# Edge sums of a graph layer: two tables used in turn by half groups, and means that are transposed onto the product

## The chip, the cores and the metric

One core of a Trainium2 chip runs the kernel. The metric is device microseconds of one execution, the median of the runs. Engines are named as in the profile: PE is TensorE's matmul, PEld its weight load, DVE VectorE, ACT ScalarE, POOL GpSimd, SP SyncE.

## The reference

```python
h = jnp.maximum(_layernorm(x, axis=-1), 0.0)                # x: 100000 x 64, f32
sums = segment_sum(edge_attr, src, num_segments=N_NODES)    # 50000 edges, src unsorted
counts = segment_sum(ones(n_edges), src, num_segments=N_NODES)
v_e = sums / jnp.maximum(counts, 1.0)[:, None]
comb = concatenate([h, v_e, global_attr[batch]], axis=1)    # batch is all zeros
out = _batchnorm(relu(comb @ W1 + b1), g1, bt1)
out = _batchnorm(relu(out @ W2 + b2), g2, bt2)
out = _batchnorm(relu(out @ W3 + b3), g3, bt3)
return x + out
```

## The kernel before

The nodes are worked on in 98 chunks (97 of 1,024 nodes and a tail). The transposed activations of all nodes stay in one large tile `Z`; 28 late chunks are parked in DRAM for a while, since the edge work needs their columns of `Z` as scratch. The program has five stretches.

1. **Clearing and the first 16 chunks.** ACT issues 36 DMAs (`clear`, L887) that write a tile of zeros over the DRAM table `edge_sums`, 715 KB each: three ahead of each of the first four chunks, one ahead of each of the next twelve, three ahead of each of the first four edge steps. Meanwhile chunks of x are loaded (SP), normalised (DVE, ACT), transposed (PE, `turn`) and kept (`keep`).
2. **Edge groups.** The 50,000 edges are worked on in 49 groups of up to 1,024 (8 tiles of 128), each in two steps of four tiles (h = 0 and 1). DVE compares the source ids of the tiles (`same_node`, L508), which gives 0/1 selection matrices and counts; in step 0 four tiles, in step 1 all eight tiles against the second four, so that an edge of the second half also finds its partners in the first. PE sums the rows of equal nodes with these matrices in a high, a middle and a low bf16 part (`sums`, L1039, L1046, L1048) and multiplies by the W1 block (`products`, L1059, L1060). ACT copies the results to `rows` (`row`, L852). DVE works out where each row goes (`targets`): of equal edges only the last one seen keeps the node's row, the others go to spare rows, so that no row is named twice. POOL then issues eight accumulating indirect DMAs, one per tile of 128 edges (`scatter`, L457), into the table; between the fourth and the fifth, and after the eighth, it works out the low part for the group after the next (`low`, L442). In the same steps one chunk of x per step is normalised and transposed, as long as there are chunks.
   A group's scatter first waits for `rows_added`, which counts all additions of the group before, since two additions to one row must not overlap (L454). `row` waits for the same counter of two groups before, because `rows` has two buffers.
3. **Layer 1.** For each chunk SP loads the sums and counts (`load_sums`, L346, four slots); DVE takes max(count, 1) (`floor`, L703) and the reciprocal (`inverse`, L710); POOL multiplies (`means`, L483); PE transposes the means in four f32 transposes (`turn_means`, L1121) and multiplies the chunk by Wa (`product1`, L1113); ACT copies the transposed means to `Z` (`keep_means`, L956); DVE adds the product (`add`, L716); ACT applies bias and relu (`relu1`, L960); DVE takes the statistics (`see`, L722). SP also brings back the parked chunks (`unpark`).
4. **Layers 2 and 3** (L1165, L996, L722).
5. **Output**: transposed back, x added, stored.

Every engine's order is written out by hand; waits are on semaphores.

## Time and profile before

| | us |
|---|---|
| median of 3 runs | 1602.32 (1600.12 to 1603.12) |
| span of the profiled execution, first to last instruction | 1602.1 |
| groups 3 to 48, start of the first scatter to start of the last (45 periods) | 154.60 to 1007.76 |
| first load of layer 1 issued | 1038.50 |
| layers 2 and 3 and the output, from the first aggregate of statistics | 1226.45 to the end |

The profiled execution has no other time than its span; it lies 0.2 us from the median. The page gives busy time of each engine, the span in 40 slices, the DMA queues, the chain of work that ended last, and the costliest groups of instructions. In the lines of instructions a start and a duration in us come first; what stands in brackets is the idle time ahead and what ended it.

### The profile page before, as it was taken

Reading aid. Unit: us, or ns where it says so; the run is one execution under the profiler, and the core shown is the slowest. Engines: PE = TensorE matmul, PEld = TensorE weight load, DVE = VectorE, ACT = ScalarE, POOL = GpSimd, SP = SyncE. Lnnn points to the kernel's source line nnn. Section 1 sums busy time; section 2 is a strip of 40 time slices with the busy share of each in tenths; the row PEclk is TensorE's granted clock in tenths of the full one; section 3 lists DMA queues with packets and bytes.
Section 4 is the critical chain, followed back from the end, with each engine's and each line's share of the span. In section 5 each row is a group of like instructions: output and inputs, shape, how many; then the busy total and the mean of one; then the engine's idle time right before and its main releaser. Section 6 shows DMA issues by size and latency. Waiting matters only on the chain.

```text
span 1602.1 us, 25335 instructions
## 1 busy us (share of the span) xinstructions
PE 1079.3 (67%) x4573; PEld 670.2 (42%) x4621; DVE 1146.9 (72%) x3761; ACT 830.4 (52%) x1866; POOL 813.8 (51%) x640
## 2 busy tenths in 40 slices
PE   2576676666666666666666767088886998966665
PEld 1354454454444444444444544043333443433433
DVE  5788887877788778878876663089997776753333
ACT  7765565555555555556553221056664664644443
POOL 4047777777677677777767777655552000000000
PEclk9977777777777676778777665599998998975555
DMA  9964544544554455556554343277652000029988
GB/s 380 355 200 80 87 80 79 84 83 79 89 89 80 79 86 113 106 106 113 111 105 65 54 48 16 22 221 213 181 146 78 0 0 0 0 87 290 300 292 291
DMA packets 153980, 195.73 MB, mean 122 GB/s; under 512 B 79424, under 2 KB 80272, under 8 KB 153956
## 3 DMA queue, kind: packets, MB, share of 16 engines
q1 hardware_dynamic: 85668, 155.90, 32.1%
q0 software_dynamic: 63104, 13.23, 15.3%
q10 hardware_dynamic: 5184, 26.36, 4.0%
q14 instruction: 18, 0.15, 0.0%
q8 instruction: 6, 0.10, 0.0%
HBM read 123.16 MB, written 72.21 MB: 122 GB/s over the span
## 4 chain that ended last, share of the span: by engine, by line
POOL 30%; DMA 20%; issue 19%; PE 14%; DVE 9%; ACT 4%; DVEq 2%; SPq 1%; ACTq 1%; POOLq 0%
POOL edge_sums L457 27%; DMA edge_sums<-Z 13%; PE ps L1165 11%; DMA work<-in_x_dram 7%; DVE small L703 4%; POOL Z L442 2%; ACT Z L867 2%; DVE Z L812 1%; PE ps L1046 1%; SPq L389 1%; ACTq L890 1%; DVE Z L716 1%; DVE ps L722 1%; DVE Z L508 1%; DVE vec L765 1%
## 5 line engine op out<-in xcount | busy, mean ns | idle before, releaser
L457 POOL DMA_INDIRECT edge_sums<-Z x392 | 620.3, 1582 | 255.5 <-DMA edge_sums<-Z 123.2
L508 DVE TENSOR_SCALAR_CACHE_REDUCE Z<-Z 128x512 bf16<-128x512 int32 (+2 forms) x588 | 516.7, 886 | 7.5 <-PE ps L1048 7.3
L1046 PE MATMUL ps<-Z 128*66 128x512 bf16 (+2 forms) x588 | 176.7, 461 | 250.0 <-POOL Z L442 250.0
L722 DVE BATCH_NORM_STATS2 ps<-Z (+2 forms) x294 | 193.2, 689 | 50.9 <-ACT Z L996 50.9
L867 ACT ACTIVATE Z<-work,small 128x64 f32<-128x64 f32 (+1 forms) x654 | 226.3, 439 | 4.9 <-DVE small L621 4.9
L1046 PEld LDWEIGHTS ps<-Z 128*66 128x66 bf16 (+1 forms) x588 | 78.8, 149 | 335.9 <-POOL Z L442 267.4
L1059 PE MATMUL ps<-Z 128*128 128x66 f32 (+1 forms) x784 | 175.4, 311 | 16.6 <-ACT Z L845 16.2
L1039 PE MATMUL ps<-Z 128*128 128x512 bf16 (+4 forms) x540 | 153.9, 412 | 35.5 <-ACT Z L837 22.2
L1060 PE MATMUL ps<-Z 66*128 66x66 f32 (+1 forms) x784 | 175.5, 311 | 0.0
L1059 PEld LDWEIGHTS ps<-Z 128*128 128x128 f32 (+1 forms) x784 | 149.1, 229 | 41.8 <-issue 20.5
L540 DVE TENSOR_TENSOR Z<-Z 128x256 f32<-128x256 f32 (+1 forms) x98 | 41.5, 423 | 172.4 <-ACT Z L831 172.4
L852 ACT COPY Z<-ps 128x264 f32<-128x264 f32 (+1 forms) x98 | 36.8, 376 | 246.0 <-DMA edge_sums<-Z 224.9
L844 ACT COPY Z<-ps 128x512 f32<-128x512 f32 (+1 forms) x98 | 57.3, 585 | 205.2 <-PE ps L1048 205.2
L442 POOL TENSOR_TENSOR Z<-Z 128x256 bf16<-128x256 f32 (+1 forms) x98 | 125.6, 1282 | 66.9 <-ACT Z L837 66.9
L1183 PE MATMUL ps<-ident,work 128*128 128x128 f32 x391 | 106.1, 427 | 67.6 <-DVE Z L812 57.5
L996 ACT ACTIVATE Z<-ps,vec 128x1024 f32 (+1 forms) x100 | 109.1, 1093 | 70.0 <-PE ps L1165 70.0
L483 POOL TENSOR_TENSOR work<-work,small 128x512 f32<-128x512 f32 x98 | 101.9, 1040 | 84.9 <-DVE small L710 84.9
L812 DVE TENSOR_TENSOR Z<-ps,work 128x512 f32 (+1 forms) x97 | 67.0, 691 | 106.5 <-DMA work<-in_x_dram 95.6
L1060 PEld LDWEIGHTS ps<-Z 66*128 66x128 f32 (+1 forms) x784 | 142.9, 227 | 0.0
L1011 ACT ACTIVATE work<-Z,vec 128x512 f32 (+1 forms) x98 | 79.4, 812 | 91.3 <-PE ps L1183 90.4
L1069 PE MATMUL ps<-ident,Z 128*128 128x128 f32 x391 | 89.5, 373 | 46.4 <-ACT Z L867 46.4
L1121 PE MATMUL ps<-ident,work 128*128 128x128 f32 x391 | 64.6, 288 | 75.6 <-POOL work L483 75.6
(98 smaller groups left out, 1657.3 us busy)
## 6 DMA issues: line engine op xcount, KB each, us to landing
work<-in_x_dram SPq DMA_DIRECT2D x178, 256.0 KB, 3.1
edge_sums<-Z ACTq DMA_DIRECT2D x36, 715.0 KB, 10.4
work<-edge_sums SPq DMA_DIRECT2D x97, 260.0 KB, 2.7
out_dram<-Z SPq DMA_DIRECT2D x97, 256.0 KB, 3.0
Z<-in_src_dram SPq DMA_DIRECT2D x48, 512.0 KB
Z<-in_edge_attr_dram SPq DMA_DIRECT2D x48, 256.0 KB
parked<-Z SPq DMA_DIRECT2D x27, 256.0 KB, 2.1
Z<-parked SPq DMA_DIRECT2D x27, 256.0 KB, 2.7
```

The source lines that it names most:

```text
L442: nc.gpsimd.tensor_tensor(low_one[b][0:n, q, 0:D], rest[h][0:n, :].rearrange("p (j c) -> p j c", j=H), high_mid[b][0:n, q, D:P], ALU.subtr ...
L457: nc.gpsimd.indirect_dma_start(out=table, out_offset=bass.IndirectOffsetOnAxis(ap=target[b][0:n, j:j + 1], axis=0), in_=rows[b][0:n, j * L ...
L508: nc.vector.tensor_scalar(sel[h][0:n, j, first_col * n:H * n].rearrange("q (i p) -> q i p", p=n), cols[:, H * h + first_col:H * (h + 1), : ...
L722: nc.vector.bn_stats(ps[:, 6 + b, bass.ds(k * 6, 6)], zc(c, tail)).then_inc(seen_sem, 1)
L867: ins = nc.scalar.activation(h_tile[b][0:n, g * D:(g + 1) * D], tile[0:n, g * D:(g + 1) * D], ACT.Relu, bias=small[0:n, NSHIFT + b, g:g + ...
L996: nc.scalar.activation(d, s, ACT.Relu, bias=bias).then_inc(z_ready[layer], n)
L1039: nc.tensor.matmul(ps[:, h, q], high_mid[b][0:n, j, :], sel[h][0:n, j, q], start=(j == 0), stop=(j == last))
L1046: nc.tensor.matmul(lo[:, q], low_one[b][0:n, j, :], sel[h][0:n, j, q], start=(j == 0), stop=False)
L1059: nc.tensor.matmul(o, sums_hm[:, q], W1b_hm, start=True, stop=False)
L1060: ins = nc.tensor.matmul(o, sums_lo[0:LOW, q], W1b_lo[0:LOW, :], start=False, stop=True)
L1165: nc.tensor.matmul(ps[:, bank, 0:w], W[:, :], zc(c, tail), start=True, stop=True).then_inc(ready, 1)
L1183: ins = nc.tensor.transpose(ps[0:n, b, j * P:(j + 1) * P], wk(3 + b)[:, j * n:(j + 1) * n], ident[:, :])
```

## The change

- There are two DRAM tables. From group 3 on, the first half of each group is added to table 0 and the second half to table 1, and each half waits only for the same half of the group before. The first three groups add both halves to table 0, one half after the other, and group 3 waits until table 1 is cleared.
- The second half no longer looks for partners in the first: `same_node`, and both rows of matmuls of `sums`, go over four tiles in step 1 instead of eight.
- Table 0's 36 clears stand ahead of the first 16 chunks (3 each for four, then 2 each for twelve); table 1's 36 stand ahead of the first eight edge steps (5, 5, 5, 5, 4, 4, 4, 4). The zero tile has 1e-30 in the count's column, so that `floor` is not needed.
- The last group is filled up to 128 partitions with edges of group 47 that are sent to spare rows, where before it had 106 partitions.
- In layer 1 SP loads both tables' chunks, DVE adds them (`merge`), takes the reciprocal, POOL multiplies, and PE multiplies the means by the identity in four f32 matmuls that accumulate on the product in PSUM (`add_means`), where before it transposed them into other banks. `keep_means` and `add` are gone; `relu1` reads PSUM. The loads of a chunk wait for `a1_ready` of the chunk four before. The second table's chunks land in the last columns of `Z`, so five chunks are unparked late, in an order of their own.

```diff
-            return [(j, max(0, j - H * h)) for j in range(H * (h + 1))]
+            return [(H * h + t, t) for t in range(H)]
...
             def load_sums(c, r, free):
                 if free:
-                    sp.wait_ge(meansT_ready, c - 3)
+                    sp.wait_ge(a1_ready, c - 3)
-                sp.dma_start(wk(r)[0:n, 0:k * ROW], nodes_of(table, c, tail)).then_inc(sums_in[r], 16)
+                sp.dma_start(wk(r), nodes_of(tables[0], c)).then_inc(sums_in[r], 16)
+                sp.dma_start(second(r), nodes_of(tables[1], c)).then_inc(sums_in[r], 16)
...
+            def group(g, b, more=True):
                 pool.wait_ge(rows_ready, 2 * g + 2)
                 pool.wait_ge(target_ready, g + 1)
-                pool.wait_ge(rows_added, ADDED * g)
+                if isinstance(g, int) and g < BOTH:
+                    pool.wait_ge(half_added[1], HALF_ADDED * g)
+                    scatter(g, b, 0, 0)
+                    if more:
+                        low(g + 2, b, 0, True)
+                    pool.wait_ge(half_added[0], HALF_ADDED * (g + 1))
+                    scatter(g, b, 1, 0)
+                else:
+                    pool.wait_ge(half_added[0], HALF_ADDED * g)
+                    scatter(g, b, 0, 0)
+                    if more:
+                        low(g + 2, b, 0, True)
+                    pool.wait_ge(half_added[1], HALF_ADDED * g)
+                    scatter(g, b, 1, 1)
+                if more:
+                    low(g + 2, b, 1, True)
...
+            pool.wait_ge(half_added[1], HALF_ADDED * BOTH)
+            pool.wait_ge(table_zeroed[1], 16 * GRAINS)
...
+            def merge(c, r, use, late=None):
+                nc.vector.tensor_tensor(a[0:n, 0:k * ROW], a[0:n, 0:k * ROW], other[0:n, 0:k * ROW],
+                                        ALU.add).then_inc(merged, 1)
...
             def layer1(k, i, first=False, see_one=True):
                 c = 4 * k + i
+                merge(c, i, k)
+                if see_one:
+                    see(2 * k + (i - 3) // 2, (i - 3) % 2, z1_ready, z1_seen)
+                inverse(c, i, not first)
...
             def row(s, g, b, h, free):
                 act.wait_ge(y_ready, s + 1)
                 if free:
-                    act.wait_ge(rows_added, ADDED * (g - 1))
+                    act.wait_ge(half_added[h], HALF_ADDED * (g - 1))
...
+            for s in range(8):
+                clear(1, sum(LATER_CLEARS[:s]), LATER_CLEARS[s])
+                step(s // 4, s % 4, first=(s < 4))
...
+            def add_means(c, r, slot=None):
                 pe.wait_ge(means_ready, c + 1)
                 for j in range(q // 2):
-                    ins = nc.tensor.transpose(ps[:, 3 + b, j * n:(j + 1) * n], wk(r)[0:n, j * P:(j + 1) * P],
-                                              ident[0:n, 0:n])
-                ins.then_inc(meansT_ready, 1)
+                    ins = nc.tensor.matmul(ps[:, r, j * n:(j + 1) * n], tile[0:n, j * P:(j + 1) * P], ident[0:n, 0:n],
+                                           start=False, stop=(j == q // 2 - 1))
+                ins.then_inc(a1_ready, 1)
```

POOL in the loop over the edge groups, before: one group, up to the fifth addition (`edge_sums` is the table, `Z` holds the scratch tiles).

```order
L453 REGISTER_ALU [waits rows_ready]
L454 REGISTER_ALU [waits target_ready]
L457 DMA edge_sums<-Z 101376x65 [waits rows_added]
L457 DMA edge_sums<-Z 101376x65 x3
L439 ISA
L441 REGISTER_ALU [waits mid_ready]
L442 TENSOR_TENSOR Z<-Z 128x4x64 [waits summed]
L457 DMA edge_sums<-Z 101376x65 x4
```

The same place with the change (`edge_sums0` and `edge_sums1` are the two tables):

```order
L496 REGISTER_ALU [waits rows_ready]
L507 REGISTER_ALU [waits target_ready]
L488 DMA edge_sums0<-Z 101376x65 [waits half0_added]
L488 DMA edge_sums0<-Z 101376x65 x3
L474 ISA
L476 REGISTER_ALU [waits mid_ready]
L477 TENSOR_TENSOR Z<-Z 128x4x64 [waits summed]
L488 DMA edge_sums1<-Z 101376x65 [waits half1_added]
L488 DMA edge_sums1<-Z 101376x65 x3
```

The one wait ahead of eight additions has become two, each ahead of four additions and each for a half that was issued four additions earlier.

POOL in the first groups, with the change (no loop there):

```order
L488 DMA edge_sums0<-Z 101376x65 [waits half1_added,rows_ready,target_ready]
L488 DMA edge_sums0<-Z 101376x65 x3
L477 TENSOR_TENSOR Z<-Z 128x4x64 [waits summed,mid_ready]
L488 DMA edge_sums0<-Z 101376x65 [waits half0_added]
L488 DMA edge_sums0<-Z 101376x65 x3
L477 TENSOR_TENSOR Z<-Z 128x4x64 [waits summed,mid_ready]
L488 DMA edge_sums0<-Z 101376x65 [waits target_ready,half0_added,rows_ready,half1_added,table1_zeroed]
```

The fourth row waits for the half that was issued just ahead of it, into the same table; the last row is group 3's, which also waits for the second table to be cleared.

## Rows read from the trace of the kernel before

**Rows 1.** The page's chain that ended last: shares of the span by line.

```profile
POOL edge_sums L457 27%; DMA edge_sums<-Z 13%; PE ps L1165 11%; DMA work<-in_x_dram 7%; DVE small L703 4%; POOL Z L442 2%; ACT Z L867 2%; DVE Z L812 1%; PE ps L1046 1%; SPq L389 1%; ACTq L890 1%; DVE Z L716 1%; DVE ps L722 1%; DVE Z L508 1%; DVE vec L765 1%
```

**Rows 2.** Two stretches: length; busy PE, PEld, DVE, ACT, POOL; clock, DMA share, GB/s.

```profile
140.00:300.00 160.00, 103.05 (x539) 72.51 (x547) 132.46 (x532) 89.45 (x253) 118.88 (x86) 0.77 0.50 82
1060.00:1200.00 140.00, 114.69 (x455) 51.99 (x454) 140.00 (x305) 91.52 (x152) 79.23 (x76) 1.00 0.67 186
```

**Rows 3.** POOL in order of time, one group of edges.

```profile
403.36 1.55 POOL L457 DMA_INDIRECT edge_sums<-Z  x1 [3.38 <-DMA edge_sums<-Z]
...
408.94 1.55 POOL L457 DMA_INDIRECT edge_sums<-Z  x1 [0.30 <-ACT Z L837]
...
411.37 1.56 POOL L457 DMA_INDIRECT edge_sums<-Z  x1 [0.17 <-issue]
...
416.94 1.55 POOL L457 DMA_INDIRECT edge_sums<-Z  x1 [0.30 <-issue]
...
421.70 1.55 POOL L457 DMA_INDIRECT edge_sums<-Z  x1 [2.22 <-DMA edge_sums<-Z]
```

**Rows 4.** ACT in order of time, at the end of that group's additions.

```profile
420.94 0.38 ACT L852 COPY Z<-ps 128x264 f32<-128x264 f32 x1 [3.56 <-DMA edge_sums<-Z]
```

**Rows 5.** The scatter's group by line: count, busy us, mean ns, idle ahead, releasers.

```profile
L457 POOL DMA_INDIRECT edge_sums<-Z x392 | 620.3, 1582 | 255.5 <-DMA edge_sums<-Z 123.2 <-issue 121.8 <-ACT Z L852 6.6
```

**Rows 6.** POOL and SP in order of time: group 3's start, last group, layer 1's first loads.

```profile
154.60 1.55 POOL L457 DMA_INDIRECT edge_sums<-Z  x1 [3.03 <-DMA edge_sums<-Z]
...
1007.76 2.74 POOL L457 DMA_INDIRECT edge_sums<-Z  x1 [2.61 <-issue]
...
1032.23 2.72 POOL L457 DMA_INDIRECT edge_sums<-Z  x1 [0.30 <-issue]
1038.50 1.79 SPq L346 DMA_DIRECT2D work<-edge_sums  x4
```

**Rows 7.** The page's DMA queues: packets, MB, share of 16 engines.

```profile
q0 software_dynamic: 63104, 13.23, 15.3%
q10 hardware_dynamic: 5184, 26.36, 4.0%
```

**Rows 8.** The clears' DMA queue from 0 to 60 us: packets, MB, share of 16 engines.

```profile
q10 hardware_dynamic: 3328, 16.97, 68.9%
```

**Rows 9.** All engines in order of time in layer 1, one chunk.

```profile
1150.00 0.66 PE L1121 MATMUL ps<-ident,work 128*128 128x128 f32 x4 [0.33 <-POOL work L483]
...
1150.49 0.18 DVE L710 RECIPROCAL small<-small 128x8 f32<-128x8 f32 x1
1150.49 1.02 PE L1113 MATMUL ps<-Z,Wa 128*128 x2
1150.59 0.63 DVE L716 TENSOR_TENSOR Z<-ps,Z 128x512 f32 x1
1150.75 1.04 POOL L483 TENSOR_TENSOR work<-work,small 128x512 f32<-128x512 f32 x1 [0.80 <-DVE small L710]
...
1151.15 0.67 DVE L703 TENSOR_SCALAR small<-work 128x8 f32<-128x8 f32 x1
...
1151.73 0.69 DVE L722 BATCH_NORM_STATS2 ps<-Z  x1
```

**Rows 10.** DVE in order of time: layer 1's first, POOL idle; then one two-input line's range.

```profile
1041.38 0.17 DVE L703 TENSOR_SCALAR small<-work 128x8 f32<-128x8 f32 x1 [44.52 <-DMA work<-edge_sums]
...
L603 DVE TENSOR_TENSOR small<-small x98: 149/160/733, 5.8 to 827.9; 128x8 f32<-128x8 f32 x97, 112x6 f32<-112x6 f32 x1
```

**Rows 11.** PE in order of time at full clock: short f32 matmuls, then a layer-2 stretch.

```profile
82.61 0.39 PE L1060 MATMUL ps<-Z 66*128 66x66 f32 x2
82.83 0.39 PE L1059 MATMUL ps<-Z 128*128 128x66 f32 x2
...
1279.81 4.46 PE L1165 MATMUL ps<-Z,Wb 128*128 x10
```

**Rows 12.** The page's DMA issues: layer 1's loads, count, KB each, us to landing.

```profile
work<-edge_sums SPq DMA_DIRECT2D x97, 260.0 KB, 2.7
```

More of the change, by code:

```diff
@@ L133, in build_kernel, with second @@
         zero = Z[:, SCR - GRAIN * ROW:SCR]
+        STAGE = HALF - 4 * NG * ROW
+        IN_PLACE = STAGE // COLS
+        assert IN_PLACE % 4 == 1 and FULL - IN_PLACE == 4
+        def second(i):
+            return Z[:, STAGE + i * NG * ROW:STAGE + (i + 1) * NG * ROW]
         (DIFF, DIFF2, NSUM, NVAR, NSTD, NRSTD, NSHIFT) = (0, 1, 2, 6, 8, 10, 12)
@@ L447, in _, with scatter @@
                     low(g, g, h, False)
-            pool.wait_ge(table_zeroed, 16 * GRAINS)
-            def scatter(g, b, tail=False, after=None):
-                n = EP if tail else P
+            pool.wait_ge(table_zeroed[0], 16 * GRAINS)
+            def scatter(g, b, h, t):
+                for j in range(H * h, H * h + H):
+                    nc.gpsimd.indirect_dma_start(
+                        out=tables[t], out_offset=bass.IndirectOffsetOnAxis(ap=target[b][:, j:j + 1], axis=0),
+                        in_=rows[b][:, j * LOW:j * LOW + ROW], in_offset=None,
+                        compute_op=ALU.add).then_inc(half_added[h], 16)
@@ L452, in scatter @@
+            def group(g, b, more=True):
                 pool.wait_ge(rows_ready, 2 * g + 2)
                 pool.wait_ge(target_ready, g + 1)
-                pool.wait_ge(rows_added, ADDED * g)
-                nc.gpsimd.nop(nofuse=True)
-                for j in range(G):
-                    nc.gpsimd.indirect_dma_start(
-                        out=table, out_offset=bass.IndirectOffsetOnAxis(ap=target[b][0:n, j:j + 1], axis=0),
-                        in_=rows[b][0:n, j * LOW:j * LOW + ROW], in_offset=None,
-                        compute_op=ALU.add).then_inc(rows_added, 16)
-                    if j == LOW_AT and after is not None:
-                        after()
@@ L464, in pair @@
-            def pair(k, last=False):
-                for b in range(2):
-                    if last and b == 1:
-                        scatter(2 * k + b, b)
-                        continue
-                    scatter(2 * k + b, b, after=lambda: low(2 * k + b + 2, b, 0, True, last))
-                    low(2 * k + b + 2, b, 1, True, last)
-            pair(0)
-            with pool.Fori(1, LOOPS - 1) as k:
-                pair(k)
-            pair(LOOPS - 1, last=True)
-            scatter(EFULL, 0, tail=True)
@@ L577, in _ @@
+                    nc.vector.tensor_tensor(target[b], masked, srcf[b], ALU.add).then_inc(target_ready, 1)
+                return [own_gap, later_ones, mask, place]
             LN = NG + 3
@@ L656, in step @@
                     ln_stats(c, cb, i, u, x_tail)
-                between = [[] for _ in range(G)]
+                between = [[] for _ in range(H)]
                 if x:
@@ L923, in step @@
                     pb = ((i + 3) % 4) // 2
-                    row(s - 1, 2 * k + (i - 1) // 2, pb, 1 - h, not first, tail and h == 1)
-            for i in range(4):
-                clear(GRAINS + (i - 4) * LAST_CLEARS, LAST_CLEARS)
-                step(0, i, first=True)
-            with act.Fori(1, PARK) as k:
+                    row(s - 1, 2 * k + (i - 1) // 2, pb, 1 - h, not first)
+            for s in range(8):
+                clear(1, sum(LATER_CLEARS[:s]), LATER_CLEARS[s])
+                step(s // 4, s % 4, first=(s < 4))
+            with act.Fori(2, PARK) as k:
                 for i in range(4):
@@ L1142, in fold @@
+            product1(IN_PLACE - 1, 0, True)
+            add_means(IN_PLACE - 2, 3)
+            for i in range(5):
+                c = IN_PLACE + i
+                pe.wait_ge(parked_late_in[i], 16)
+                product1(c, c % 4, True)
+                add_means(c - 1, (c - 1) % 4, LATE_SLOTS[i - 1][0] if i else None)
+            add_means(FULL, FULL % 4, LATE_SLOTS[4][0])
             def fold(layer):
```

470 lines of the change are left out of this document (227 added, 243 removed).

## Prediction

> **What bounds the kernel now.** I read the chain of waits first: the scatter line L457 holds 27% of the span and the additions' own DMA another 13% [rows 1]. No other line is near. The stretches show where: from the first scatter to 1038 us POOL is the engine that sets the pace, although DVE is busy for 132 of 160 us there [rows 2]. In layer 1 DVE has no idle time at all, 140 of 140 us, and PE is busy for 115 at a granted clock of 1.00, the 2.4 GHz level [rows 2].
>
> One group of edges shows the pace. From 403.36 to the next group's first addition at 421.70 are 18.34 us [rows 3]. Additions start every 1.86 us (411.37 to 416.94 are three of them), and an addition with the subtraction `low` behind it takes 2.43 (408.94 to 411.37), so `low` costs 0.57. Eight additions and two `low` make 8 x 1.86 + 2 x 0.57 = 16.0 us of work. The rest is the wait for all of the group's additions: the last starts at 416.94, ACT's `row`, which waits for the same counter, starts at 420.94, 4.00 us later [rows 4], and POOL goes on 0.76 us after that. In total 123 us of POOL's idle time ahead of L457 end with such a DMA [rows 5]. Between the starts of group 3 and group 48 lie 853.2 us, 45 periods of 18.96 [rows 6].
>
> **Groups 3 to 48: one wait becomes two that are over.** Each half now waits for the same half of the group before. That half's last addition started 1.86 + 0.57 + 4 x 1.86 + 0.57 = 10.4 us earlier, and needs 4.0 [rows 3, 4]. So the wait is hidden by the other half's four additions; were they gone, 4.76 us would return. The period is then 16.0 us and what two passed waits cost POOL's queue. No row shows a wait that is already over. Below, it is nothing; above, 0.76 us each, as after a real one, which gives 17.5. I take 0.3 each, 16.6, since the sequence ahead of `low` has waits as well and the two are back to back in 0.57. Saved: 45 x (18.96 - 16.6) = **106 us**; ends 133 (16.0) and 66 (17.5).
>
> Who could be late next? DVE loses four 512-wide comparisons per group and PE eight 512-wide matmuls, so both get easier; PE and ACT were busy for 103 and 89 of 160 us as it was [rows 2], and POOL's idle time ended with ACT's `row` in 6.6 us only [rows 5]. `row` no longer waits for a whole group but for its half, so ACT frees its step earlier. With less work PE will spend more time at 1.2 GHz; its work lies beside POOL's and costs nothing until a group's matmuls fill 16 us.
>
> **The start.** All 36 clears of table 0 now lie ahead of the chunks, where the first 60 us had room for 16.97 MB of them at 68.9% of the engines, 283 GB/s, or 410 if they had all [rows 8]. Their sum is 26.36 MB per table [rows 7]; after 60 us 35.75 MB of both are left, which ends 87 us later at 410 GB/s and 126 later at 283: between 147 and 186. The first three groups are six half batches in series. One takes 3 x 1.86 + 4.00 + 0.76 + 0.57 = 10.9 us undisturbed, six 65; from the old start near 97 us (154.60 less three periods [rows 6]) group 3 would begin at 162. But they run among the clears. A scatter packet takes 0.153 x 16 x 1602.1 / 63104 = 0.062 us, a clear's packet 0.040 x 16 x 1602.1 / 5184 = 0.198, and an addition has 63104 / 392 = 161 packets, 10 per engine [rows 7, 5]. If each waits behind a clear's packet, four additions take 8 us longer, and six half batches 48: group 3 at 210. I take the middle, 186, as the clears run out before the third group is through. Lost against 154.60: **31 us**, ends 7 and 55.
>
> One rule speaks to this place. The Trainium skill, "DMA: Bandwidth & Descriptors", section "Queues, rings and completion order", says that each DMA engine goes round its queues and drains a whole packet before it switches. By that the upper end, 210, would be nearer, and the time about 1568; no row here has scatter and clears together, so the middle stands.
>
> **The last group.** Its additions start 3.03 to 3.5 us apart, seven gaps in 24.5 us (1007.76 to 1032.23), the last lasts 2.72 instead of 1.55, and the first load of layer 1 follows at 1038.50 [rows 6]. With 128 partitions I price it like the others: 7 x 1.86 + 0.4 = 13.4 and 5.1 to the load. Gained: **12 us**. SP's two loads per slot add under 1 us to the first landing, inside the layer's term.
>
> **Layer 1.** Now a chunk takes 140 / 76 = 1.84 us, by POOL's 76 multiplications in that stretch [rows 2]. Four things could pace the new one.
> - *PE.* The product is 0.89 (ten records of a 512-column f32 pair in 4.46 us, two to a product) [rows 11]. A 128-column f32 matmul against the identity is two records. A transpose of that shape is one, and after four of them PE starts the product 0.49 us later: 0.122 each [rows 9]. A 66-column f32 record is 0.111 (0.22 per pair) and a 512-column one 0.446 [rows 11]; the straight line between gives 0.158 for 128. So eight records cost 0.98 to 1.26, and PE 1.87 to 2.15 per chunk.
> - *DVE and POOL.* `merge` has two SBUF inputs of 520 columns; the nearest row is the 512-column `add`, 0.63 [rows 9]. DVE itself has 0.63 + 0.69 + 0.18 = 1.5 and would be easy. But `floor` lasts 0.67 and ends with POOL's multiplication (1150.75 + 1.04 = 1151.79 against 1151.82), while it took 0.17 with POOL idle [rows 9, 10]; and a two-input line of eight elements in the edge stretch took up to 0.73 where 0.16 is its median [rows 10]. So I take `merge` and the multiplication to exclude each other: 0.63 + 1.04 = 1.67 per chunk.
> - *DMA.* 532 KB per chunk, and 131 KB more where chunks are unparked. 186 GB/s took a share of 0.67 [rows 2], so 278 GB/s fill the engines: 1.92 and 2.39 us.
> - *The slot loop.* From the end of `add_means` to that of the chunk four later: two loads, 2.7 us to landing [rows 12] and the second 0.7 later; `merge` 0.63; `see` 0.69; reciprocal and handover 0.26; a neighbour's `merge` 0.63; the multiplication 1.04; half a product 0.45; 0.98. That is 8.1, with the loads' waiting 8.4: 2.1 per chunk.
>
> I take the loop's 2.1, as it lies among the others: 98 x (2.1 - 1.84) = 25, and 4 for the last five chunks, whose loads wait for slots and for their unparking: **29 us** lost; ends 6 (1.87) and 58 (2.4). The exclusion has a page too. The Trainium skill, "GPSIMD Engine Reference", section "Specifications", has VectorE and GpSimd contend where a VectorE instruction has two SBUF inputs. The two rows agree; without it the loop would be 0.63 / 4 = 0.16 shorter per chunk and the time some 15 us less.
>
> `keep_means`, `add` and `floor` were beside or on DVE's path and are inside the 1.84. Layers 2 and 3 and the output are untouched.
>
> **Sum.** 1602.1 - 106 + 31 - 12 + 29 = **1544 us**. This is against the profiled span, which is 0.2 us under the median of the runs.
>
> **Rivals.**
> 1. *Slower: another wait takes the place.* POOL's period stays at 18.3, because `low` for the second half, queued on POOL between the halves, finds ACT's `mid` late, which stands behind `row`, and `row` behind its half's additions. Then only 45 x 0.62 = 28 us are saved, and 1602 - 28 + 31 - 12 + 29 = 1622. The point of decision: periods over 17.9 lose. For it: ACT's `row` did wait for the additions [rows 4]. Against it: that wait now ends half a group earlier, and 6.6 us of POOL's idle time in all ended with `row` [rows 5]. Chance 0.05, with it the case that half batches do not overlap at all.
> 2. *Scatter alternates with clears*: group 3 at 210, 1544 + 24 = 1568. Chance 0.13.
> 3. *Layer 1 is filled by DMA*: 2.4 per chunk, 1544 + 29 = 1573. For it the 278 GB/s; against it, the clears' stretch moved more, 283 GB/s on one queue at 68.9% [rows 8]. Chance 0.13.
> 4. *Cheap start and a layer at PE's 1.87*: 1544 - 24 - 23 = 1497. Chance 0.08.
>
> **How the numbers follow.** The forecast has 0.60; the remaining 0.01 is no change. A measurement of this kernel tells 0.2% from nothing. Faster has 0.60 + 0.13 + 0.13 + 0.08 = 0.94, same 0.01, slower 0.05. The range takes in rivals 2 and 3 and the period's spread of -27 and +40 on one side at a time: 1509 to 1583.
>
> **What would show it.** POOL: eight additions 1.86 apart and hardly any idle time ended by an addition's DMA; a period near 16.6 from group 3. Group 3 starting near 186. `merge` at 0.6 when alone and longer beside the multiplication; PE nearly always busy in layer 1; chunks 2.1 apart. The forecast is wrong if POOL waits for `rows_ready`, `target_ready` or `mid_ready` in the loop, if an addition takes more than 1.86 with two tables in use, or if layer 1 takes over 2.5 per chunk.

## The result, and the profile after

The change takes 1557.73 us (median of 4 runs, 1555.6 to 1558.45) against 1601.22 of the kernel before (1599.59 to 1603.12): a ratio of 0.974, 95% interval 0.9713 to 0.9767. The profiled execution has a span of 1555.8 us; the forecast of 1544 was for that, so 11.8 us are missing. Faster was right and the range held the time; the terms of the sum were off on both sides, by -12.6 and +24.3 us, so that the total came out as near as it did is partly luck.

| term | rows | forecast | measured |
|---|---|---|---|
| groups 3 to 48, 45 periods | 193.32 to 930.16 | -106 (16.6 each) | -116.3 (16.37 each) |
| group 3's start | 193.32 against 154.60 [rows 6] | +31 | +38.7 |
| last group, to layer 1's first load | 930.16 to 946.58, against 30.74 [rows 6] | -12 | -14.3 |
| layer 1, first load to first aggregate | 946.58 to 1179.32, against 187.95 | +29 | +44.8 |
| the rest | 1179.32 to the end | 0 | +0.8 |

The measured terms add up to -46.3, which is 1602.1 - 1555.8.

**The groups.** The chain that ended last and the scatter's group, from the page; in the latter the idle time ahead of the additions stands behind the second bar.

```profile
POOL edge_sums L488 26%; DMA edge_sums<-Z 12%; PE ps L1181 11%; DMA work<-in_x_dram 7%; POOL work L538 5%; ACTq L927 2%; POOL Z L477 1%; DVE Z L853 1%; ACT Z L904 1%; SPq L424 1%; DVE vec L806 1%; PE ps L1134 0%; PE ps L1199 0%; PE ps L1127 0%; PE ps L1073 0%
L488 POOL DMA_INDIRECT edge_sums<-Z x392 | 618.3, 1577 | 140.9 <-issue 103.9
```

Against [rows 5] the additions are as busy as they were (620 us), and of the 123 us of idle time that a DMA ended 36.7 are left, nearly all ahead of the first batches (below). The waits of POOL from 300 to 920 us say it outright: columns are engine and line, what it waited for, us in total, times, longest.

```profile
POOL edge_sums L488 <- issue: 80.6, 299, 0.3
POOL edge_sums L488 <- DMA edge_sums<-Z: 0.9, 3, 0.3
```

POOL in order of time, one group, to be laid beside [rows 3]: each line of L488 is an addition, L477 is `low`.

```profile
398.39 1.55 POOL L488 DMA_INDIRECT edge_sums<-Z  x1 [0.17 <-issue]
...
403.95 1.55 POOL L488 DMA_INDIRECT edge_sums<-Z  x1 [0.30 <-issue]
404.96 1.49 POOL L477 TENSOR_TENSOR Z<-Z 128x256 bf16<-128x256 f32 x1
406.62 1.79 POOL L488 DMA_INDIRECT edge_sums<-Z  x1 [0.17 <-issue]
408.71 1.55 POOL L488 DMA_INDIRECT edge_sums<-Z  x1 [0.30 <-issue]
...
412.42 1.55 POOL L488 DMA_INDIRECT edge_sums<-Z  x1 [0.30 <-issue]
...
414.83 1.55 POOL L488 DMA_INDIRECT edge_sums<-Z  x1 [0.17 <-issue]
```

Halves start 8.23 and 8.21 us apart, none waits for an addition. Yet the chain above still has the additions' DMA at 12%. In order of time it shows why:

```profile
395.98 3.60 DMA edge_sums<-Z
```

The last addition of a half starts at 395.98 and lands 3.60 us later; POOL's queue, which runs ahead of the engine, passes the wait for it at 399.60, 7.02 us before the first addition behind that wait starts (406.62). The engine is meanwhile at work on the other half's additions, from 398.39 on. So the landing is still in the chain, but it is covered and costs the engine no idle time.

The period has 0.37 us over the 16.0 of work; the forecast took 0.6, for the two waits. The rows do not put it down to the waits: from 412.42 to 414.83, with `low` and a wait between, are 2.41, as much as the 2.43 without such a wait in [rows 3]. What is longer is `low` at 404.96 (1.49, the other one takes 1.25) and the addition at 406.62, which stands 2.09 from the next. From 200 to 860 us 43 of the 321 additions last about 1.79, and each of them starts within 0.13 us behind VectorE's L594, a subtraction with two SBUF inputs (additions that L594 overlaps otherwise are not longer). 37 of the 80 `low` last about 1.5, each beside L586, a product of two SBUF inputs. The excess is 10.4 and 8.6 us in 40 periods, enough for the 0.37. That the two engines hinder each other there is the likely cause; no run took these instructions away.

**The start.** POOL in order of time: the first `low`, the first addition of each of the six half batches, and group 3.

```profile
76.26 0.67 POOL L477 TENSOR_TENSOR Z<-Z 128x256 bf16<-128x256 f32 x1 [57.43 <-ACT Z L876]
...
109.24 1.70 POOL L488 DMA_INDIRECT edge_sums<-Z  x1 [0.30 <-issue]
...
127.22 1.55 POOL L488 DMA_INDIRECT edge_sums<-Z  x1 [8.66 <-DMA edge_sums<-Z]
...
142.93 1.55 POOL L488 DMA_INDIRECT edge_sums<-Z  x1 [7.62 <-DMA edge_sums<-Z]
...
158.12 1.55 POOL L488 DMA_INDIRECT edge_sums<-Z  x1 [7.40 <-DMA edge_sums<-Z]
...
171.21 1.55 POOL L488 DMA_INDIRECT edge_sums<-Z  x1 [5.29 <-DMA edge_sums<-Z]
...
180.82 1.55 POOL L488 DMA_INDIRECT edge_sums<-Z  x1 [1.79 <-DMA edge_sums<-Z]
...
193.32 1.55 POOL L488 DMA_INDIRECT edge_sums<-Z  x1 [4.69 <-DMA edge_sums<-Z]
```

Two things are late. The first addition comes at 109.24, where the forecast started from 97; it was 96.14 before. And the half batches last 18.0, 15.7, 15.2, 13.1, 9.6 and 12.5 us where 10.9 was the undisturbed price: 18.7 more in all. Why the front is late is in two further views, ACT in order of time and the DMA of 60 to 110 us:

```profile
92.14 5.55 ACTq L927 DMA_DIRECT2D edge_sums<-Z  x5
97.73 0.41 ACT L876 CAST Z<-Z 128x256 bf16<-128x256 f32 x1 [5.22 <-issue]
```

```profile
DMA packets 4711, 20.68 MB, mean 414 GB/s; under 512 B 651, under 2 KB 651, under 8 KB 4709
q10 hardware_dynamic: 3701, 18.82, 92.4%
```

The clears' queue holds 92.4% of the 16 engines, and ACT, which issues the clears, is held at it: five cost 5.55 us ahead of `mid` (L876), on which that step's `low` and sums wait, and four `low` stand ahead of the first addition.

**Layer 1.** All engines in order of time, late in the layer, where no chunk is unparked any more; L538 is the multiplication, L755 `merge`, L771 the statistics of three chunks back, L764 the reciprocal.

```profile
1079.53 1.04 POOL L538 TENSOR_TENSOR work<-work,small 128x512 f32<-128x512 f32 x1 [1.34 <-DVE small L764]
...
1079.68 1.45 DVE L755 TENSOR_TENSOR work<-work,Z 128x520 f32<-128x520 f32 x1 [0.23 <-DMA Z<-edge_sums]
...
1081.06 0.69 DVE L771 BATCH_NORM_STATS2 ps<-Z  x1
...
1081.66 0.18 DVE L764 RECIPROCAL small<-work 128x8 f32<-128x8 f32 x1
1081.91 0.70 DVE L755 TENSOR_TENSOR work<-work,Z 128x520 f32<-128x520 f32 x1
...
1081.91 2.60 POOL L538 TENSOR_TENSOR work<-work,small 128x512 f32<-128x512 f32 x2 [1.34 <-DVE small L764]
```

The first `merge` starts 0.15 us behind the multiplication, lasts 1.45 and ends at 1081.13, 0.56 behind the multiplication's end (1080.57). The second starts together with the next multiplication and takes 0.70, and that multiplication is the one that is stretched. So the two exclude each other. The Trainium skill, "SBUF — State Buffer", section "SBUF: two separate sides", says that whichever of two such instructions starts first holds the shared interface for its whole length. The first pair agrees with it, and so does a pair of e4 below, in which `merge` starts first.

Where `merge` comes second, as here, the engines take turns: multiplication, rest of `merge`, statistics, reciprocal, next multiplication, 2.38 us from 1079.53 to 1081.91. From the first reciprocal (950.76) to that of the 93rd chunk (1154.88) a chunk takes 204.12 / 92 = 2.22 us, against 1.84 before and 2.1 forecast. The last five chunks, DVE and SP in order of time:

```profile
1154.88 0.18 DVE L764 RECIPROCAL small<-work 128x8 f32<-128x8 f32 x1
...
1156.95 1.77 SPq L398 DMA_DIRECT2D Z<-parked  x4
...
1167.30 4.86 SPq L392 DMA_DIRECT2D work<-edge_sums  x6
...
1170.59 0.70 DVE L755 TENSOR_TENSOR work<-work 128x520 f32<-128x520 f32 x1 [9.70 <-DMA work<-edge_sums]
1171.33 0.20 DVE L764 RECIPROCAL small<-work 128x8 f32<-128x8 f32 x1
...
1175.03 0.19 DVE L764 RECIPROCAL small<-work 112x6 f32<-112x6 f32 x1
```

They take 20.15 us instead of five times 2.22, since three of them load only after the parked chunks are back and a slot is free.

### The profile page after: what moved, and what is told of

It reads as the page before. It is cut to its first block, busy times and chain, and to the rows that moved or that the text cites. A ratio compares the mean times of both kernels' runs of the same rounds, so it can differ in the third digit from the quotient of the medians.

```text
span 1555.8 us, 24116 instructions
## 1 busy us (share of the span) xinstructions
PE 1097.3 (71%) x4620; PEld 743.9 (48%) x4620; DVE 953.0 (61%) x3223; ACT 781.3 (50%) x1768; POOL 823.9 (53%) x640
## 4 chain that ended last, share of the span: by engine, by line
POOL 33%; issue 24%; DMA 19%; PE 13%; DVE 3%; ACTq 3%; ACT 2%; SPq 1%; POOLq 0%; DVEq 0%
POOL edge_sums L488 26%; DMA edge_sums<-Z 12%; PE ps L1181 11%; DMA work<-in_x_dram 7%; POOL work L538 5%; ACTq L927 2%; POOL Z L477 1%; DVE Z L853 1%; ACT Z L904 1%; SPq L424 1%; DVE vec L806 1%; PE ps L1134 0%; PE ps L1199 0%; PE ps L1127 0%; PE ps L1073 0%
## 5 line engine op out<-in xcount | busy, mean ns | idle before, releaser
L488 POOL DMA_INDIRECT edge_sums<-Z x392 | 618.3, 1577 | 140.9 <-issue 103.9
L562 DVE TENSOR_SCALAR_CACHE_REDUCE Z<-Z 128x512 bf16<-128x512 int32 (+3 forms) x392 | 301.4, 773 | 23.7 <-PE ps L1064 23.4
L1062 PE MATMUL ps<-Z 128*66 128x512 bf16 (+3 forms) x392 | 125.0, 473 | 221.0 <-POOL Z L477 221.0
L771 DVE BATCH_NORM_STATS2 ps<-Z (+2 forms) x294 | 193.4, 689 | 53.3 <-ACT Z L1016 52.0
L1073 PE MATMUL ps<-Z 128*128 128x66 f32 x784 | 205.1, 355 | 3.4 <-ACT Z L883 2.5
L1074 PE MATMUL ps<-Z 66*128 66x66 f32 x784 | 198.6, 346 | 0.0
L1073 PEld LDWEIGHTS ps<-Z 128*128 128x128 f32 x784 | 170.6, 269 | 15.0 <-ACT Z L883 8.4
L477 POOL TENSOR_TENSOR Z<-Z 128x256 bf16<-128x256 f32 x98 | 128.2, 1308 | 88.8 <-ACT Z L876 88.8
L538 POOL TENSOR_TENSOR work<-work,small 128x512 f32<-128x512 f32 x98 | 109.6, 1126 | 121.7 <-DVE small L764 121.7
L1074 PEld LDWEIGHTS ps<-Z 66*128 66x128 f32 x784 | 166.0, 261 | 0.0
L1134 PEld LDWEIGHTS ps<-ident,work 128*128 128x128 f32 (+1 forms) x782 | 101.5, 197 | 123.1 <-POOL work L538 109.2
L1134 PE MATMUL ps<-ident,work 128*128 128x128 f32 (+1 forms) x782 | 112.4, 288 | 55.2 <-POOL work L538 55.1
L755 DVE TENSOR_TENSOR work<-work,Z 128x520 f32<-128x520 f32 x93 | 90.3, 971 | 78.4 <-DMA Z<-edge_sums 77.5
L1056 PE MATMUL ps<-Z 128*128 128x512 bf16 (+3 forms) x392 | 121.8, 460 | 23.2 <-ACT Z L876 18.4
```

The lines of the kernel that those rows point to most:

```text
L477: nc.gpsimd.tensor_tensor(low_one[b][:, q, 0:D], rest[h].rearrange("p (j c) -> p j c", j=H), high_mid[b][:, q, D:P], ALU.subtract).then_in ...
L488: nc.gpsimd.indirect_dma_start(out=tables[t], out_offset=bass.IndirectOffsetOnAxis(ap=target[b][:, j:j + 1], axis=0), in_=rows[b][:, j * L ...
L538: nc.gpsimd.tensor_tensor(tile[0:n, 0:k * D].rearrange("p (g c) -> p g c", c=D), tile[0:n, 0:k * ROW].rearrange("p (g c) -> p g c", c=ROW) ...
L562: nc.vector.tensor_scalar(sel[h][:, t, t * P:H * P].rearrange("q (i p) -> q i p", p=P), cols[:, j:H * (h + 1), :], srcf[b][:, j:j + 1], 0. ...
L771: nc.vector.bn_stats(ps[:, 6 + b, bass.ds(k * 6, 6)], zc(c, tail)).then_inc(seen_sem, 1)
L1056: nc.tensor.matmul(ps[:, h, q], high_mid[b][:, j, :], sel[h][:, t, q], start=(t == 0), stop=(t == H - 1))
```

## The experiments

Times are medians; "span" is that of the profiled run, to be laid against the change's 1555.8. Layer 1 is counted from its first load to the first aggregate of statistics, 232.7 us in the change. Two figures for its chunks are the mean distance of reciprocals from the ninth to the 46th chunk, where parked chunks are brought back as well, and from the 49th to the 93rd: 2.22 and 2.16 in the change. The cuts of code leave out the empty instruction (`nop`) behind a wait.

### The wait of the groups

**e1: wait for the whole group.**

```diff
                     pool.wait_ge(half_added[0], HALF_ADDED * g)
+                    pool.wait_ge(half_added[1], HALF_ADDED * g)
                     scatter(g, b, 0, 0)
...
-                    pool.wait_ge(half_added[1], HALF_ADDED * g)
                     scatter(g, b, 1, 1)
```

> Groups from 3 on wait for both halves of the group before ahead of their first addition; tables, comparisons and all other work stay as in the change. Theory (the gain is the hidden wait): the last addition's 4.0 us to landing and the 0.76 us behind it are no longer covered, so the period of 16.37 us grows by 4.76 less the 1.86 + 0.57 that follow an addition anyway, to 18.7, and the time rises by 45 x 2.33 = 105 us to about 1661, slower than before the change. Rival (the gain is the four comparisons and eight matmuls less per group): the period stays at 16.4 to 17 and the time within 30 us of the change's.

Measured: 1704.31 us, a span of 1703.1, 147 more than the change; group 3 starts at 193.81, group 48 at 1080.35, 19.70 a period. POOL in order of time:

```profile
407.33 1.55 POOL L488 DMA_INDIRECT edge_sums<-Z  x1 [0.31 <-issue]
...
414.07 1.57 POOL L488 DMA_INDIRECT edge_sums<-Z  x1 [4.49 <-DMA edge_sums<-Z]
```

The rival falls: with all the lighter comparisons and matmuls in place the period is longer than before the change. The theory holds, but the wait is dearer than its price, 6.74 us from the last addition to the next group where [rows 3] have 4.76. From group 47 to group 48, where no edges are loaded any more, it is 3.95 (1076.40 to 1080.35). The loads of edges beside it (issued from 408.48 to 409.49) are a suspect, but the group in [rows 3] has them too (418.30 to 419.31), so why it is longer here stays open. Over all 45 groups it is 5.9 on average, and 5.2 before the change.

**e10: the low part on VectorE.** POOL's two subtractions per group go to the comparisons of the same step.

```diff
-                        low(g + 2, b, 0, True)
...
-                    low(g + 2, b, 1, True)
...
+                between[3].append(lambda: low(s, b, h, not first))
                 same_node(s, g, b, h, first and i < 2, between)
```

> The low part of the edge features is worked out on VectorE, within the comparisons of the same step, instead of on POOL between the additions. Theory P (POOL's queue alone sets the period of 16.37: eight additions of 1.86, two subtractions of 0.57 and two waits of 0.2): the period falls to eight additions and two waits, 15.2 to 15.4, and the time by 45 to 50 us. Rival (PE, busy 74% at a granted clock of 0.62, ACT and VectorE are next, in a chain from rest to high, mid, low, sums and products): a period of 16 to 17 and POOL waiting for rows; no gain or a loss of up to 30 us.

Measured: 1494.67 us, ratio 0.9352 (0.9317 to 0.9386), a span of 1491.1, 64.7 less than the change. From group 3 (195.19) to group 48 (869.00) a period lasts 14.97. POOL in order of time, from group 3's last addition to group 4's first, and a longer addition later on:

```profile
208.11 1.54 POOL L475 DMA_INDIRECT edge_sums<-Z  x1 [0.30 <-issue]
209.96 1.54 POOL L475 DMA_INDIRECT edge_sums<-Z  x1 [0.30 <-issue]
...
415.50 1.73 POOL L475 DMA_INDIRECT edge_sums<-Z  x1 [0.31 <-issue]
417.53 1.54 POOL L475 DMA_INDIRECT edge_sums<-Z  x1 [0.30 <-issue]
```

So after the change POOL's own queue is the bound of the groups. Across the boundary are 1.85 us, as between any two additions: the wait costs nothing there, and eight additions take 14.77 (195.19 to 209.96). The 14.97 come from single additions like the one at 415.50, which again starts just behind two-input work of VectorE (415.39). With what it did to its neighbours a subtraction had cost 0.7, not 0.57. PE is not late at 15 us either, though busy 80 of 100 us at a granted clock of 0.64 there (300 to 400 us).

**e6: the last group with 106 partitions.**

```diff
+                p = slice(0, P - AGAIN // G if isinstance(g, int) and g == EFULL else P)
                 for j in range(H * h, H * h + H):
...
-                        out=tables[t], out_offset=bass.IndirectOffsetOnAxis(ap=target[b][:, j:j + 1], axis=0),
-                        in_=rows[b][:, j * LOW:j * LOW + ROW], in_offset=None,
+                        out=tables[t], out_offset=bass.IndirectOffsetOnAxis(ap=target[b][p, j:j + 1], axis=0),
+                        in_=rows[b][p, j * LOW:j * LOW + ROW], in_offset=None,
```

> Leaves out the last 22 partitions (176 edges) of the last group's additions, so that they have 106 partitions as before the change. Theory (the number of partitions sets the pace of the last group): additions of group 48 stand 3.0 to 3.5 us apart instead of 1.86, and the time from its start to layer 1's first load grows from 16.4 to about 28 us, 12 more in all. Rival (they were apart because of the wait for all additions, or of the loads beside them): within 2 us of the change.

Measured: a span of 1566.0, 10.2 more. Two additions of the last group, POOL in order of time:

```profile
929.64 2.75 POOL L488 DMA_INDIRECT edge_sums<-Z  x1 [0.30 <-issue]
932.69 2.72 POOL L488 DMA_INDIRECT edge_sums<-Z  x1 [0.30 <-issue]
```

They stand 3.05 us apart, the others 3.02 to 3.04, with nothing waited for, against 1.86 with 128 partitions. It is the number of partitions. From the group's start (929.64) to layer 1's first load (956.90) are 27.26 us against 16.42: 10.8 of the 14.3 that the change won there.

### The start

**e7: the second table's clears later**, and **e9: two single-table groups.**

```diff
-LATER_CLEARS = (5, 5, 5, 5, 4, 4, 4, 4)
+LATER_CLEARS = (0, 0, 0, 0, 9, 9, 9, 9)
```

> The second table's 36 clears stand ahead of edge steps 4 to 7, nine each, and none ahead of steps 0 to 3. Theory S (ACT is held at issuing, 1.24 us a clear, 20 clears in the steps up to the first addition): the first addition comes at 98 us instead of 109.2, group 3 at 180 to 186 instead of 193.3, and the time falls by 7 to 13. Theory D (the DMA engines are the bound until both tables are cleared): the clears end later by what the engines idle in steps 0 to 3, and group 3 stays at 193, within 3 us.

```diff
-BOTH = 3
+BOTH = 2
...
                     pool.wait_ge(half_added[1], HALF_ADDED * g)
+                    if isinstance(g, int) and g == BOTH:
+                        pool.wait_ge(table_zeroed[1], 16 * GRAINS)
                     scatter(g, b, 1, 1)
...
-            pool.wait_ge(table_zeroed[1], 16 * GRAINS)
```

> Only groups 0 and 1 add both halves to the first table; group 2 adds its second half to the second table, after waiting there for its clears. Theory D (the DMA engines, full until 176 us, set when the clears end; the serial halves set the rest): group 2 starts at 171 as in the change, its second half at about 180, when the clears have landed, and group 3 at 188 instead of 193.3: 5 us less. Rival (the half's wait for additions among the clears is the bound): group 3 at 193 and no difference.

Measured: e7 1556.05 us (span 1554.9), e9 1550.51 (span 1549.6). POOL of e7 in order of time, its first addition and group 3; then the DMA of e7 from 60 to 100 us:

```profile
94.06 1.70 POOL L488 DMA_INDIRECT edge_sums<-Z  x1 [0.29 <-issue]
...
192.10 1.55 POOL L488 DMA_INDIRECT edge_sums<-Z  x1 [3.83 <-DMA edge_sums<-Z]
```

```profile
DMA packets 3167, 11.40 MB, mean 285 GB/s; under 512 B 743, under 2 KB 743, under 8 KB 3163
```

The first addition comes 15.2 us earlier, so ACT was held by the clears as theory S says; and group 3 gains 1.2, the time that theory D gives. But it is not the wait for the clears that ends last: the second table's last clear lands at 169.4 us in the change and at 183.0 in e7, both ahead of group 3, whose start ends a wait for additions in both. The engines moved 285 GB/s there where the change moved 414 from 60 to 110 us, and the half batches paid for it later, among the clears and behind an ACT that issues nine of them a step: the six take 98.0 us instead of 84.1. In e9 group 2's second half follows its first at once (170.98 and 178.96), the clears being over, and group 3 starts at 187.10: 6.2 us, about what was expected.

### Layer 1

**e2: the reciprocal ahead of the statistics.**

```diff
                 merge(c, i, k)
+                inverse(c, i, not first)
                 if see_one:
                     see(2 * k + (i - 3) // 2, (i - 3) % 2, z1_ready, z1_seen)
-                inverse(c, i, not first)
```

> In layer 1 the reciprocal stands ahead of the statistics of the chunk three back, instead of behind them. Theory A (a chunk's pace is POOL's multiplication 1.04, then merge, which cannot run beside it, 0.56, statistics 0.61, reciprocal 0.18 and its handover): reciprocals 2.39 us apart come 1.91 apart, as they do among the last chunks of the change's trace (1171.33 to 1173.24), until the loads bound the layer; 10 to 20 us less in all. Theory B (the DMA engines are the bound, 91% busy for the first half of the layer): nothing in the first 46 chunks, under 5 us in all. Theory C (PE's product and four matmuls are the bound): no difference.

Measured: 1544.55 us, span 1543.3; layer 1 217.4 us, 15.3 less. Chunks 2.08 and 2.02 apart. DVE and POOL in order of time:

```profile
1101.07 0.20 DVE L764 RECIPROCAL small<-work 128x8 f32<-128x8 f32 x1
1101.35 1.04 POOL L538 TENSOR_TENSOR work<-work,small 128x512 f32<-128x512 f32 x1 [1.18 <-DVE small L764]
1101.45 0.70 DVE L771 BATCH_NORM_STATS2 ps<-Z  x1 [0.17 <-issue]
...
1102.06 0.90 DVE L755 TENSOR_TENSOR work<-work,Z 128x520 f32<-128x520 f32 x1
...
1103.08 0.20 DVE L764 RECIPROCAL small<-work 128x8 f32<-128x8 f32 x1
1103.36 1.04 POOL L538 TENSOR_TENSOR work<-work,small 128x512 f32<-128x512 f32 x1 [0.96 <-DVE small L764]
```

The statistics now run beside the multiplication, at their usual 0.70, and the turn falls from 2.38 to 2.01. The gain is that of theory A; B and C allowed less. But the edit also takes the statistics out of the round of the four slots, 0.61 us or 0.15 per chunk, some 14 us: e2 alone does not tell the turn from that round.

**e3: no merge**, and **e4: one load.**

```diff
-                nc.vector.tensor_tensor(a[0:n, 0:k * ROW], a[0:n, 0:k * ROW], other[0:n, 0:k * ROW],
-                                        ALU.add).then_inc(merged, 1)
...
-                dve.wait_ge(merged, c + 1)
```

> Leaves out the merge: both tables' chunks are loaded, but the second table's sums are not added, and the reciprocal waits for the loads alone. Theory A (merge and multiplication exclude each other): chunks of 2.22 us fall to what the loads allow, about 2.05 with unparking (29.1 MB in 91% of 100 us) and 1.8 to 1.9 without, 20 to 30 us less. Theory B (loads): at most 9 us less. Theory C (PE): no difference.

```diff
-                sp.dma_start(second(r), nodes_of(tables[1], c)).then_inc(sums_in[r], 16)
+                if not free:
+                    sp.dma_start(second(r), nodes_of(tables[1], c)).then_inc(sums_in[r], 16)
```

> Leaves out the second table's loads from the fifth chunk on (the merge adds the first chunks' sums again and again), except in the last five chunks; every instruction of DVE, POOL and PE stays. Theory A (merge, statistics, reciprocal and multiplication in turn): with the data always there merge can go ahead of the multiplication more often, and chunks stay at 2.1 to 2.4 us, within 15 us of the change's time. Theory B (loads): chunks fall to PE's 1.9, 30 us less. Theory C (PE): no difference.

Measured: e3 a span of 1539.6, layer 1 218.3 (14.4 less), chunks 2.07 and 2.00; e4 a span of 1528.0, layer 1 203.7 (29.0 less), chunks 1.86 and 1.88. Neither came as theory A had it: e3 lies between A and B, and e4 came as theory B. Without `merge` the layer stays at what the loads give, 2.0 and not 1.85, and the waits of e3's DVE from 960 to 1140 us show it:

```profile
DVE ps L764 <- DMA Z<-edge_sums: 77.7, 62, 3.1
```

And with the data at hand the turns are shorter although every instruction is there. DVE and POOL of e4 in order of time:

```profile
1100.15 0.18 DVE L765 RECIPROCAL small<-work 128x8 f32<-128x8 f32 x1
1100.25 0.64 DVE L756 TENSOR_TENSOR work<-work,Z 128x520 f32<-128x520 f32 x1
1100.41 2.39 POOL L539 TENSOR_TENSOR work<-work,small 128x512 f32<-128x512 f32 x2 [1.34 <-DVE small L765]
...
1101.43 0.18 DVE L765 RECIPROCAL small<-work 128x8 f32<-128x8 f32 x1
```

`merge` starts 0.16 us ahead of the multiplication and wins the turn, the next reciprocal follows 1.28 later, and two multiplications stand together: 1.28 and 2.46 in turn, 1.87 on average. In the change `merge` waits for the second load (0.23 us ahead of 1079.68), misses that place by 0.15 us, and then waits for a whole multiplication. Between 955 and 1150 us 67 merges of the change wait for their second load, 47.6 us in all. So the 2.22 is made by both: a load that is a little late, and an exclusion that turns a little into 1.04.

**e5: the second load a chunk earlier**, and **e8: one matmul of four**, both on e2.

```diff
+            def load_second(c, r, free):
+                if free:
+                    sp.wait_ge(merged, c - 3)
+                sp.dma_start(second(r), nodes_of(tables[1], c)).then_inc(sums_in[r], 16)
...
                     load_sums(4 * k + i, i, True)
+                    load_second(4 * k + i + 1, (i + 1) % 4, True)
```

> On top of the reciprocal ahead of the statistics: the second table's chunk is loaded one chunk earlier, as soon as the merge of the chunk four back has read its slot, so that only the first table's load waits for the means of the chunk four back. Theory L (with the reciprocal first, the loop of four slots is the bound, 8.0 / 4 = 2.0 us: the second load lands 0.43 + 3.8 after the slot comes free, the first 3.2): a chunk falls from 2.02 to 1.91 (multiplication, merge, reciprocal) without unparking, and layer 1 from 217.4 us to about 210; time about 7 below the run before it. Theory C (PE, shown busy 79 of 80 us): chunks stay at 2.0. Theory B (DMA, 88 to 95% busy): 1.91 at the end, under 2 us less in the first 46 chunks.

```diff
-                for j in range(q // 2):
+                for j in range(q // 2 - 1, q // 2):
                     ins = nc.tensor.matmul(ps[:, r, j * n:(j + 1) * n], tile[0:n, j * P:(j + 1) * P], ident[0:n, 0:n],
```

> On top of the reciprocal ahead of the statistics: leaves out three of the four matmuls against the identity per chunk, so that three quarters of the means are missing from the product. PE loses 0.8 us per chunk. Theory C (PE is the bound once the reciprocal goes first): chunks fall from 2.02 to 1.9, the next bound, at once. Theory L (the slot loop): it contains the four matmuls and shortens by 0.8, a quarter of it per chunk: 1.85 by the loop, 1.91 by DVE and POOL. Theory B (DMA): no more than 2 us in all. L and C give the same here; L is told from C by the run with the second load ahead.

Measured: e5 1539.07 us (span 1538.7), layer 1 215.3, chunks 2.01 and 1.98; e8 a span of 1536.8, layer 1 209.7, chunks 1.98 and 1.98. The stretch from 1060 to 1135 us of e8, columns as in [rows 2]:

```profile
1060.00:1135.00 75.00, 53.45 (x152) 20.50 (x152) 66.75 (x115) 26.00 (x38) 39.37 (x39) 1.00 0.89 270
```

PE is busy for 53.45 us, in the same stretch of e5 for 75.00 of 75.00, and the chunk is 1.98 in both. So PE was busy and not the bound; in e4 it did all its matmuls at 1.86 to 1.88. Nor were the loads: no `merge` waits for one in this stretch of either run. With the reciprocal first the turn of multiplication, `merge` and reciprocal is left, at 1.98 to 2.00. The 1.91 expected of it was the shortest turn seen, not the usual one.

### All together

**e11: all of these, and the last five chunks; e12: also fewer clears ahead of the first steps.** e11 takes e2, e5, e9 and e10, and:

```diff
-            return Z[:, STAGE + i * NG * ROW:STAGE + (i + 1) * NG * ROW]
+            return Z[:, STAGE + (3 - i) * NG * ROW:STAGE + (4 - i) * NG * ROW]
...
             late_sums(0)
+            sp.wait_ge(merged, IN_PLACE - 1)
+            for i in range(3):
+                late_unpark(i)
             late_sums(1)
```

> All that the runs pointed to, on top of the change: reciprocal ahead of the statistics, the second table's load one chunk ahead, two single-table groups in place of three, the low part on VectorE; and new, the last five chunks: the slots of the second table are laid out in reverse and three of the five parked chunks are fetched before the second of the five loads, one merge earlier, and the third load waits for one chunk less. If each gain has its own place they add up: 1491.1 less 17 (layer 1's two), less 6 (the start), less 5 to 7 (the last five chunks in 13 to 15 us instead of 20): 1460 to 1463. If two share a cover (the start's, where ACT's row and not the additions is late with the low part on VectorE): 1466 to 1470.

```diff
-LATER_CLEARS = (5, 5, 5, 5, 4, 4, 4, 4)
+LATER_CLEARS = (3, 3, 3, 3, 6, 6, 6, 6)
```

> The run before it, with three of the second table's clears ahead of each of edge steps 0 to 3 and six ahead of each of steps 4 to 7, instead of five and four. Theory D (the DMA engines set when the clears end): no difference over 2 us as long as they never run dry. Theory S (ACT is held at issuing clears, and the rows of the first groups are late): the first addition 4 to 6 us earlier, and 3 to 6 us less in all.

Measured: e11 1461.07 us, ratio 0.9132 (0.9114 to 0.915), a span of 1456.7 where 1460 to 1463 was expected: the gains add up. The last five chunks take 12.5 us instead of 20.15. e12 1455.91 us (0.9094, 0.9071 to 0.9117), the fastest: its first addition comes at 95.92 instead of 105.38. With two single-table groups it is ACT's `row` that group 2 waits for, 10.50 us until 173.19 in e11; in e12 it starts at 165.00, and group 3 at 181.43 instead of 188.44. So fewer clears ahead of the first steps help here, which they did not in e7. The two ranges of runs overlap by little (1451.78 to 1459.05, 1458.52 to 1461.96); the 5 us are likely, not sure.

## Why the prediction was right, and where it was not

- **Groups.** Right in mechanism (e1), and no other wait took the place: POOL's own work is what was left (e10). Mis-sized was the price of a wait that is covered: 0.3 taken, nothing to be seen in the rows, 10 us in 45 periods. What the period does have over 16.0 is of another kind. That "an addition takes more than 1.86" was named as a sign of being wrong, and one in seven or eight does, by 0.23, beside two-input work of VectorE; a `low` beside such work takes as much more. The granted clock fell from 0.77 [rows 2] to 0.67 in the stretch from 140 to 300 us, as foreseen, and cost POOL no wait. Rival 1 did not occur: `row`, `mid` and targets ended 0.3 us of POOL's idle time from 300 to 920 us.
- **The start.** 186 was forecast, 193.32 came. The step that failed is "from the old start near 97 us": the first addition came at 109.24, as ACT is held at the issue of clears and the 36 clears ahead of the chunks fill the engines. The prediction had counted the clears' bytes and not who issues them. The other step, half of the 48 us of alternation, was near: 18.7 measured. e7 adds that an earlier first addition does not by itself bring group 3 forward: the half batches then run among clears for longer. The Trainium skill, "DMA: Bandwidth & Descriptors", section "Queues, rings and completion order", has each engine go round its queues and drain a whole packet before it switches. As the prediction worked it out from rows, each half batch would take 8 us more by that. The first takes 7.1 more, the next 4.8, 4.3 and 2.2, the last two -1.3 and 1.6, after the clears have landed: the price is near what the first paid.
- **The last group.** 14.3 instead of 12. e6 gives back 10.8 of it, with the cause as assumed. The other 3.5 are one gap: the old last group's additions do not stand "3.03 to 3.5 us apart", but 3.03, and once 6.29 (1019.88 to 1026.17) with 3.56 of idle time that the profile puts down to nothing.
- **Layer 1.** The term that was mis-sized most: 44.8 for 29. Some 11 of the 16 us lie in the pace, 2.22 for 2.1, and some 6 in the last five chunks, 20.15 us where 5 x 2.1 + 4 was taken. In the pace two steps failed. First, `merge` and the multiplication "exclude each other: 0.63 + 1.04 = 1.67 per chunk". The exclusion is there, but the sum of the two is not the turn. The statistics and the reciprocal stand between them on DVE, and the multiplication waits for the reciprocal: 1.04 + 0.56 + 0.61 + 0.18 = 2.39. In the forecast they stood in DVE's own 1.5 and in the loop of four slots, where a quarter of them counts, but not in the turn. The Trainium skill, "GPSIMD Engine Reference", section "Specifications", has VectorE and GpSimd contend where a VectorE instruction has two SBUF inputs. `merge` has two, and its rows agree; of the two rows that the prediction set beside that sentence, `floor` has only one.

  Second, that loop has the second load's landing 3.4 us behind the start; it is issued 0.43 behind the first (1079.58, 1080.01) and lands 4.0 later in the median. With 4.4 the loop's own sum is 9.1 to 9.4, an estimate of 2.3 per chunk, and without the two merges in it 1.96 to 2.03, near the 2.0 to 2.07 of e3. How much of 2.22 is the turn's and how much the loop's stays open; e3 and e4 show that it takes both.

  PE, forecast at 1.87 to 2.15, is no bound down to 1.86 (e4). Rival 3, the DMA at 2.4, does not hold: e2 has 2.08 with unparking, at 96% of the engines, and the engines moved 317 GB/s there (960 to 1050 us), so 278 GB/s did not fill them.
- **The range.** Its lower end, 1509, is 8 us under what the period's -27 gives (1544 - 27 = 1517); the time lies far from it.

## What to carry to other kernels

A second buffer that lets other work cover a wait gave back 116 us here (147 by e1, which puts a wait back), but its clearing, merging and loading are paid where engines are already full; price them at the engine that issues them as well as at the one that moves the bytes. Where two engines exclude each other, add up what stands between their turns in program order, not only the two instructions: putting one reciprocal ahead of one statistics call was worth 13 us, in the turn or in the round of the slots. When a queue has become the bound, look for what else is in it that another engine can do: two small subtractions moved off POOL were worth 65 us, more than the change itself.

## What had not been expected of the hardware

An accumulating indirect DMA of 106 partitions holds POOL for 2.72 us and one of 128 for 1.55 (e6); here a tile filled up with rows that nobody reads is cheaper than a short one. A wait for a DMA that lands while earlier additions still run costs POOL nothing that the rows show (1.85 us across it in e10). Some additions and subtractions of POOL last some 0.23 us longer, all of them beside two two-input instructions of VectorE (L586, L594); that these are the cause is likely, not shown. A DMA issue holds its engine longer while the clears fill the DMA engines: ACT needs 0.35 us for a clear of 715 KB at the least, 1.24 in the median, and up to 4.8. PE can be shown busy for 75.00 of 75.00 us and yet not be what the stretch waits for (e5 against e8).
